# A four-stage unit in one kernel: later Silu and part casts, limits inside the second attention's block, causal maxima masked by VectorE

### What is the reference?

```python
# layer 1: causal attention (16 heads of 8), then a small recurrent layer and a feed-forward
scores = einsum('bhqd,bhkd->bhqk', q, k) / sqrt(8)
scores = where(triu(ones(s, s), 1), -inf, scores)
attn = softmax(scores) @ v
# layer 3: state-space unit, 256 channels, 16 states
x, z = split(h @ in_proj_w, 2)
x = silu(causal_depthwise_conv(x, conv_w, conv_b))
delta = softplus(x @ x_proj_w[:, :64] @ dt_proj_w + dt_proj_b)
h_t = exp(delta * A) * h_t-1 + delta * B_t * x_t ; y_t = h_t . C_t + D * x_t
out = (y * silu(z)) @ out_proj_w
# layer 4: attention in two token classes
sim = (q_gate_n * q_n).sum(-1).mean(-1)
pos = (sim - sim.min()) / (sim.max() - sim.min()) > 0.9
out = where(pos, attention over keys with pos, attention over keys without)   # + 5 register tokens
```

### What does the change do?

The causal mask of the maxima's diagonal tiles is no longer added by TensorE: VectorE reads the scores and a mask tile (`LATER`, zero with a masked triangle at its end) and takes the maximum of their sum in one `tensor_tensor_reduce`, whose sum is written to a scratch tile. In the state-space unit ScalarE's Silu block goes from slot 8a to 8b, the cast of the second part from slot 15b to 0b of the next unit; GpSimd's last part and its stores come one step later. The block of the limits is gone: its work stands at the start of the second attention's block. The buffers of the second attention are cleared by GpSimd at the end of the state-space unit, group 0 is loaded there without its mask rows, groups 1 and 2 by ScalarE's queue after the mask rows are made, and the mask rows of the first three groups go from SBUF to SBUF.

```diff
         ZEROS = work[:, 19, :]
+        LATER = work[:, 20, 0:CH]
+        SUMS = [work[:, 20, CH + i * CH // 2:CH + (i + 1) * CH // 2].bitcast(BF16) for i in range(2)]
         SA = [ps[:, i, :] for i in range(3)]
...
-                if i == 0:
-                    pe.wait_ge(loaded[p], k * LOAD)
+                if i == 0 and NX and gi < NB:
+                    pe.wait_ge(x_loaded[p], 16 * 14)
+                    pe.wait_ge(x_masked[p], 16 * 4 * GH)
+                elif i == 0:
+                    pe.wait_ge(loaded[p], (k - 1 if NX else k) * LOAD)
                 unit, at = part_of(i)
...
                 if pr == "x":
-                    pe.wait_ge(s_xrows[p], 16 * GH)
                     for at in ring:
...
                     mm = nc.tensor.matmul(dst2[par][:, 0:width], q_cols(p, 2 * pr + par, qt * P, P)[rows, :],
-                                          KP[p][rows, pr, half * CH:half * CH + width], start=True, stop=not diag)
-                if diag:
-                    for part in range(2):
-                        for par in range(2):
-                            rows = slice(RT * par, RT * par + RT)
-                            at = width - P + 64 * part
-                            mm = nc.tensor.matmul(dst2[par][:, at:width], w["ident_h"][rows, part, :], w["mask_qk_h"][rows, part, 64 * part:P],
-                                                  start=False, stop=part == 1)
+                                          KP[p][rows, pr, half * CH:half * CH + width], start=True, stop=True)
                 mm.then_inc(sems["scores1"], 1)
...
                         dst = m_cat[:, v % 2, half, c:c + 1]
-                    nc.vector.tensor_reduce(dst, SA[bank_at(gi, i, par) % 3][:, 0:width], AX.X,
-                                            ALU.max).then_inc(sems["scores1_read"], 1)
+                    src = SA[bank_at(gi, i, par) % 3][:, 0:width]
+                    if diag:
+                        if gi * NU + 2 * i + par - 1 > 0:
+                            dve.wait_ge(sems["scores1_read"], gi * NU + 2 * i + par - 1)
+                        nc.vector.tensor_tensor_reduce(out=SUMS[par][:, 0:width], in0=src, in1=LATER[:, CH - width:CH], scale=1.0,
+                                                       scalar=-3.0e38, op0=ALU.add, op1=ALU.max,
+                                                       accum_out=dst).then_inc(sems["scores1_read"], 1)
+                    else:
+                        nc.vector.tensor_reduce(dst, src, AX.X, ALU.max).then_inc(sems["scores1_read"], 1)
                 if at == 0 and v > 0:
...
+        def limits(dve, d, lim_run):
+            lim = small[:, 0, 0:4]
+            count = [0]
+            def link(ins):
+                count[0] += 1
+                ins.then_inc(d["chain"], 1)
+                dve.wait_ge(d["chain"], count[0])
+            link(nc.vector.tensor_tensor(lim[:, 0:1], lim_run[0][:, 0:1], lim_run[1][:, 0:1], ALU.min))
+            link(nc.vector.tensor_tensor(lim[:, 1:2], lim_run[0][:, 1:2], lim_run[1][:, 1:2], ALU.max))
+            link(nc.vector.tensor_tensor(lim[:, 2:3], lim[:, 1:2], lim[:, 0:1], ALU.subtract))
+            link(nc.vector.reciprocal(lim[:, 3:4], lim[:, 2:3]))
+            for b in range(B):
+                sims = h0[:, b * S:(b + 1) * S]
+                link(nc.vector.tensor_scalar(sims, sims, lim[:, 0:1], lim[:, 3:4], ALU.subtract, ALU.mult))
+                nc.vector.tensor_scalar(sims, sims, 0.9, None, ALU.is_gt).then_inc(d["sign"], 1)
         def run_attention(tag, causal, loads=()):
             t = attention(tag, causal)
             sems, NO, NX, NQ, NP1, LEAD = (t[n] for n in ("sems", "NO", "NX", "NQ", "NP1", "LEAD"))
             ahead = [min(2, GROUPS - 1 - g) for g in range(GROUPS)]
-            v_init, s_w2 = sem(f"{tag}_v_init"), sem(f"{tag}_w")
+            v_init, s_w2, s_later = sem(f"{tag}_v_init"), sem(f"{tag}_w"), sem(f"{tag}_later")
             s_init = [sem(f"{tag}_init{p}") for p in range(NB)]
-            s_xrows = t["s_xrows"]
+            x_masked = t["x_masked"]
+            if NX:
+                d = {k: sem("d_" + k) for k in ("chain", "sign", "rows", "regs", "stored")}
+                mask_rows = w["W1"][:, :, :].rearrange("p e n -> p (e n)")[:, 0:2 * S].bitcast(BF16)
+            if NX:
+                assert QW == 2 * (GH * CH + GH * XQ)
             with nc.Block() as block:
                 @block.sync
                 def _(sp):
                     for q in range(NO):
                         sp.sem_inc(t["o_stored"][q], 16)
-                    for g in range(NB):
-                        sp.wait_ge(s_init[g], 1)
-                        t["sp_load"](sp, g, g)
-                        if NX:
-                            for j in range(GH):
-                                r = RT * (j % 2) + R_MASK
-                                sp.dma_start(x_cols(g, j)[r:r + 2, :], a["x_rows"]).then_inc(s_xrows[g], 16)
+                    if NX:
+                        sp.wait_ge(d["regs"], 1)
+                        for g in range(NB):
+                            for r in (0, RT):
+                                for k in range(2):
+                                    row = slice(r + R_MASK + k, r + R_MASK + k + 1)
+                                    src = mask_rows[RT + 32 * k:RT + 32 * k + 1, 0:S]
+                                    for i in range(2):
+                                        sp.dma_start(KP[g][row, i, :], src).then_inc(x_masked[g], 16)
+                                    src = mask_rows[32 * k:32 * k + 1, 0:S].rearrange("p (h n) -> p h n", h=2)
+                                    for j in (r // RT, r // RT + 2):
+                                        sp.dma_start(t["q_halves"](g, j)[row, :, :], src).then_inc(x_masked[g], 16)
+                        for b in range(0, B, 2):
+                            sp.wait_ge(d["regs"], b + 2)
+                            for k, (dram, row) in enumerate(((scratch_q, R_MASK), (scratch_q, R_MASK + 1), (scratch_k, R_MASK),
+                                                             (scratch_k, R_MASK + 1))):
+                                dst = dram[b * H:(b + 2) * H, row, :].rearrange("(b h) n -> h b n", b=2)
+                                src = mask_rows[32 * k:32 * k + H, b * S:(b + 2) * S].rearrange("h (b n) -> h b n", b=2)
+                                sp.dma_start(dst, src).then_inc(d["stored"], 16)
+                        sp.wait_ge(d["stored"], 16 * 4 * (B // 2))
+                    else:
+                        for g in range(NB):
+                            sp.wait_ge(s_init[g], 1)
+                            t["sp_load"](sp, g, g)
                     t["sp_rows"](sp, 0, 0, 0)
                     for name in loads:
                         dst = w[name][tuple(slice(None) for _ in w[name].shape)]
                         sp.dma_start(dst, a[name]).then_inc(s_w2, 16)
                     for g in range(GROUPS):
+                        if NX and g == 2:
+                            sp.wait_ge(c_stored, 16 * 2 * NS * 2 * B)
                         t["sp_step"](sp, g, g % NB, g + 1 < GROUPS, g + NB < GROUPS)
...
                     act.preload_act_table_set("natural_log_exp_and_others")
+                    if NX:
+                        for b in range(B):
+                            act.wait_ge(d["sign"], b + 1)
+                            nc.scalar.activation(mask_rows[:, b * S:(b + 1) * S], h0[:, b * S:(b + 1) * S], ACT.Identity,
+                                                 scale=col("mask_mul"), bias=col("mask_add")).then_inc(d["rows"], 1)
+                            act.wait_ge(d["rows"], b + 1)
+                            nc.scalar.activation(mask_rows[:, b * S:b * S + REG], h0[:, b * S:b * S + REG], ACT.Identity,
+                                                 scale=0.0, bias=col("mask_reg")).then_inc(d["regs"], 1)
+                        for g in range(1, NB):
+                            first_load(act, g)
                     for g in range(GROUPS):
                         t["act_step"](act, g, g % NB, g > 0)
                     t["act_copy"](act, GROUPS - 1, NO - 1)
                 @block.vector
                 def _(dve):
-                    nc.vector.memset(KP[0], 1.0).then_inc(s_init[0], 1)
+                    if NX:
+                        limits(dve, d, lim_run)
+                    else:
+                        nc.vector.memset(KP[0], 1.0).then_inc(s_init[0], 1)
+                        dve.wait_ge(s_later, 2)
                     for i in range(LEAD):
...
                 def _(pool):
-                    for p in range(1, NB):
-                        pool.memset(KP[p], 1.0).then_inc(s_init[p], 1)
-                    for p in range(NB):
-                        pool.memset(VP[p], 0.0).then_inc(v_init, 1)
-                        pool.wait_ge(v_init, 2 * p + 1)
-                        pool.memset(VP[p][:, :, :, HD:2 * HD], 1.0).then_inc(v_init, 1)
```

(74 more changed lines are left out.)

### What did one profiled run look like?

How to read it: one execution, slowest core, us unless ns; L and a number is a source line. 1 busy time by engine, 2 the same in 40 slices (tenths; PEclk the granted TensorE clock), 3 DMA queues, 4 the chain that set the end, 5 groups by cost and what they waited for, 6 DMA issues and landing times. The chain is left out here.

```text
span 2564.6 us, 38437 instructions
## 1 busy us (share of the span) xinstructions
PE 2103.2 (82%) x13830; PEld 822.3 (32%) x13830; DVE 1870.0 (73%) x3042; ACT 1501.4 (59%) x2165; POOL 668.7 (26%) x911
## 2 busy tenths in 40 slices
PE   4479999996989889688787787764999999999974
PEld 2223333331434478233333333220222222222212
DVE  3378888882636256488777777846899999999943
ACT  4426666665454556455554554531777777777774
POOL 0100000000000066576677767841000000000000
PEclk8669999998999989899998988975999999999997
DMA  4531111112000012122222212221001010111003
GB/s 119 157 124 49 58 49 46 57 42 101 26 0 0 0 63 78 44 66 67 66 79 75 74 59 76 85 60 49 24 28 41 28 39 31 35 34 30 26 20 94
DMA packets 128932, 141.03 MB, mean 55 GB/s; under 512 B 31400, under 2 KB 90376, under 8 KB 128400
## 3 DMA queue, kind: packets, MB, share of 16 engines
q1 hardware_dynamic: 126704, 134.48, 17.4%
q0 software_dynamic: 2048, 4.20, 0.5%
HBM read 83.27 MB, written 53.74 MB: 53 GB/s over the span
## 5 line engine op out<-in xcount | busy, mean ns | idle before, releaser
L608 DVE TENSOR_REDUCE m_cat<-ps 128x1 f32<-128x512 f32 (+3 forms) x1824 | 1041.4, 628 | 122.8 <-PE ps L487 72.0
L581 ACT ACTIVATE work<-ps 128x1024 f32<-128x1024 f32 (+3 forms) x896 | 785.3, 932 | 384.7 <-PE ps L517 223.5
L487 PE MATMUL ps<-work 50*128 50x512 bf16 (+3 forms) x1792 | 509.3, 376 | 141.8 <-DMA work<-scratch_q 61.3
L548 PE MATMUL ps<-work 128*32 128x512 f32 (+3 forms) x3584 | 439.5, 562 | 0.7 <-ACT work L581 0.5
L487 PEld LDWEIGHTS ps<-work 50*128 50x128 bf16 x1792 | 133.8, 93 | 676.7 <-DVE m_cat L608 520.6
L1993 POOL TENSOR_TENSOR work<-work 128x512 f32<-128x512 f32 x256 | 326.3, 1281 | 91.7 <-DVE work L1883 87.1
L517 PE MATMUL ps<-work 53*128 53x512 bf16 (+3 forms) x1792 | 282.8, 358 | 22.0 <-ACT work L581 14.0
L1623 PE MATMUL ps<-work,w_ident 128*128 128x512 f32 x512 | 267.2, 649 | 1.9 <-DVE w_W L1890 1.4
L1763 ACT ACTIVATE ps<-work,a_neg 128x512 f32<-128x512 f32 x256 | 174.8, 688 | 132.0 <-DVE work L1883 131.4
L629 POOL CAST m_parts<-m_neg 40x128 bf16<-40x128 f32 x48 | 13.7, 285 | 882.9 <-DVE m_neg L620 882.9
L1871 DVE TENSOR_TENSOR work<-work,ps 128x1024 f32<-128x1024 f32 x128 | 154.1, 1204 | 46.5 <-PE ps L1615 36.6
(11 more groups left out here) (302 smaller groups left out, 2556.0 us busy)
## 6 DMA issues: line engine op xcount, KB each, us to landing
work<-scratch_c SPq DMA_DIRECT2D x128, 256.0 KB, 3.2
scratch_o<-work SPq DMA_DIRECT2D x64, 256.0 KB, 2.3
work<-scratch_k SPq DMA_DIRECT2D x128, 100.0 KB
work<-scratch_q SPq DMA_DIRECT2D x128, 100.0 KB
scratch_q<-work SPq DMA_DIRECT2D x48, 128.0 KB, 2.4
scratch_k<-work SPq DMA_DIRECT2D x48, 128.0 KB, 2.4
scratch_q<-w_W SPq DMA_DIRECT2D x48, 128.0 KB, 2.8
scratch_k<-w_W SPq DMA_DIRECT2D x48, 128.0 KB, 2.7
```

What stands on the lines that cost most here:

```text
L487: mm = nc.tensor.matmul(dst2[par][:, 0:width], q_cols(p, 2 * pr + par, qt * P, P)[rows, :], KP[p][rows, pr, half * CH:half * CH + width], ...
L548: mm = nc.tensor.matmul(OB[32 * j:32 * j + 32, off:CH], VP[p][:, kc, j, :], src, start=(kc == 0), stop=(kc == lastk[qh]))
L581: nc.scalar.activation(EB[slot_at[n]][pr][:, :, off:CH], SB[pr][:, :, off:CH], ACT.Exp, scale=SCALE).then_inc(sems["exp_done"], 1)
L608: nc.vector.tensor_reduce(dst, SA[bank_at(gi, i, par) % 3][:, 0:width], AX.X, ALU.max).then_inc(sems["scores1_read"], 1)
```

### What were the times without the change?

| | before |
|---|---|
| time, median of 3 (lowest to highest) | 2566.3 us (2565.12 to 2569.89) |
| profiled execution: time, span | 2566.42 us, 2564.6 us |
| busy: PE / DVE / ACT / POOL | 2103.2 / 1870.0 / 1501.4 / 668.7 us |
| 320 to 384 us (first attention): PE / DVE / ACT busy of 64 us, granted clock | 59.78 / 54.78 / 44.20, 1.00 |
| 1474 to 1538 us (state-space unit): PE / DVE / ACT / POOL busy of 64 us | 54.20 / 50.63 / 36.24 / 39.81 |
| mask products of the maxima (L494), 1,024 in all | 96.0 us busy |

### What happened to the run time?

Change in run time: -1.7%.

| | before | after |
|---|---|---|
| time, median (lowest to highest) | 2565.77 us (2565.12 to 2569.89, 4 runs) | 2523.14 us (2520.48 to 2525.68, 4 runs) |
| profiled execution: time, span | 2566.42, 2564.6 us | 2525.68, 2523.9 us |
| ratio after / before, 95% interval | | 0.983 (0.9817 to 0.9843) |

A forecast was written before the change was run, and what follows sets the result against it. It took TensorE, then VectorE, to bound the first attention, and ScalarE's stalls to count in the state-space stage, where no engine is full. 2566.3 - 10 - 12 - 10 = 2534 us, range 2498 to 2572.

The forecast's parts named there:

- State-space unit: State-space stage: moving the cast behind the next decay saves about 2 us a unit, the later Silu nearly nothing; together 12 us less.
- Start of the second attention: Between the last store and the first maximum of the second attention: 28 us become 18 us, 10 less.
- First attention: First attention: without mask products TensorE drops to about 20 us a group, VectorE limits at 27.4 us; 10 us less over 16 groups.
- The way to a slower kernel: First attention: if the new operation costs 0.2 us more than the plain reduction, 31.2 us a group, about 2595 us in all.

### Why the prediction's sum held and its steps missed

**The main cause of the 42.6 us (2565.77 to 2523.14 us) is the pair of moves in the state-space unit.** Alone on the kernel before they took it from 2566.68 to 2537.7 us, and the stage from 607.3 to 580.0 us. The forecast was 2534 us (2498 to 2572): the time lies in its range, 11 us below its point, and the terms by which it was reached were off by 15 us one way and 6 us the other. That they partly cancel, in a range 74 us wide, is luck.

1. *State-space unit: 12 us, nearly all from the casts, nearly nothing from the Silu block.* This step failed. The stage lost 27.4 us. It was right that ScalarE stood at the end of each unit in a wait for GpSimd's subtraction (27.2 us in six units) and that this fell away (3.0 us). It was wrong that the Silu block's place is worth nearly nothing: in the earlier slot the whole block stood ahead of the step's second decay, and VectorE stood 4.0 to 4.3 us in each unit; with the block behind the decay the gap is 2.2 to 3.4 us, and the follow-up gaps at slot 11 went from 8.0 to 1.9 us in six units. With the Silu block put back the stage took 598.4 us, with the casts put back 598.5 us. So each move alone is worth only 8.8 us, and both together 27.4. The late Silu alone saved 15.2 us in six units at those two places, but 3.9 came back as waiting at step 4 of the units, and the first and the last unit grew by 1.6 and 1.9 us, to 64.2 and 66.9; with the casts late too, nothing came back at step 4, VectorE's idle time at the start of the units fell from 19.8 to 9.8 us, which no move alone brings, and the last unit became 3.4 us shorter. That the ScalarE queue's wait for GpSimd at the end of the unit is what swallows the early gain is argued: with late Silu and early casts that wait is still 27.2 us.

2. *Start of the second attention: 10 us.* Right, and mis-sized a little. From the last store to the first maximum 27.7 us became 19.4, 8.3 less; this part alone took the kernel from 2566.68 to 2557.23 us. What ends the wait now is the transfer of mask rows from SBUF, as had been counted on. The second attention that follows is 0.9 us longer.

3. *First attention: 10 us, because TensorE would lose 6 of its 26 us a group with the mask products, and VectorE, with 0.08 us more for each masked maximum, 26.6 us a group, would be the limit at 27.4 us.* Both terms failed, and the group time came out all the same, by luck: groups at the full granted clock take 27.45 us, against 28.10 before. TensorE's busy time fell only from 26.0 to 24.8 us a group. The 96.0 us of mask products had been taken for time that falls away; in the trace of the kernel before they cover 77.3 us between 192 and 576 us, and for only 2.9 of these no other product is in hand. VectorE's busy time rose only from 24.1 to 24.4 us: the accumulator read of 82 ns is there, but it starts together with the next instruction, and a masked maximum of 512 columns costs 0.61 us from start to start against 0.60. The stretch gained 5.8 us rather than 10 (6.8 us were lost again with the mask alone put back on TensorE). What is missing lies in the groups with a lower granted clock: 5 of 14 had 0.89 to 0.94 and took 28.3 to 30.4 us, 8.5 us more in all than at the mean of the others; in the kernel before it was one group. What sets the pace of a group stays open. With the mask of the maxima left out altogether the kernel took 2518.86 us, a ratio of 0.9807 (0.9782 to 0.9831) against 0.983 (0.9817 to 0.9843), and a group at the full clock 27.31 us; but that frees VectorE of only 0.4 us a group, so it doesn't exclude VectorE. Nor do the runs exclude TensorE, still busy for 24.8 of 27.45 us. That the exchange of three score banks between the two sets the pace is only argued: no run changed the number of banks.

4. *The way to a slower kernel, 0.2 us more for each masked maximum,* didn't come: from start to start it is 0.01 us more.

### What carries over to other kernels?

In an engine's queue that carries several interleaved jobs, look at what stands ahead of the instruction that the scan or the product waits for, and put long blocks right behind it rather than ahead: a block of 4.8 us cost VectorE 4.3 us ahead of the decay and 2.6 us behind it. Gaps that the trace puts down to nothing are the place to look, since the late instruction there has no wait of its own. Measure two such moves together as well as apart: here each was worth 8.8 us and the pair 27.4. And before a group of instructions is priced at its busy time, look at what runs beside it: mask products of 77.3 us took 8.5 us of TensorE's busy time with them, and an accumulator read of 82 ns cost VectorE 0.01 us.

### What did the runs show of the hardware?

A maximum of a sum of a PSUM and an SBUF operand, with the sum written out as bf16, takes as long as the plain maximum from PSUM (685 and 686 ns for 512 columns); its accumulator read of 82 ns starts together with the next instruction, so that the next one follows after 0.61 us in place of 0.60. The granted clock of TensorE between 192 and 576 us was 1.00 (the level of 2.4 GHz) in the kernel before, with TensorE busy for 355.17 us, and 0.97, between the levels, in the kernel after, with 346.71 us: taking products away didn't leave the rest at the full clock throughout. It was 1.00 in the three other kernels with the mask products and 0.97 to 0.99 in the four without them.
